# A transformer block on one core: the query and key biases by element loads in place of matmuls and a copy

## What was changed

Four loads on ScalarE's queue write the four columns of biases, one element of 4 bytes at a time, from device memory into the bias row of `wqk`. They stand behind the load of the third stage's patches and ahead of ScalarE's first computation. The matmuls that turned the biases, ScalarE's copy of the row and the waits between them are gone. The first keys wait for the four loads; the turn of the output weights now has the wait for `small` that stood ahead of the bias matmuls.

```diff
@@ ScalarE
-            def copy_bias():
-                sc.wait_ge(pe_bias, 1)
-                sc.activation(wqk[C:C + 1, 1], biasB[C:C + 1, 0:2 * D], ACT.Copy).then_inc(bias_copied, 1)
...
             sc.dma_start(x_sb[:, 1], x_in[1]).then_inc(in_x[2], 16)
+            for j, (a, n) in enumerate(((0, P), (P, P), (2 * P, D - P), (P + D, D - P))):
+                sc.dma_start(wqk[C:C + 1, 1, a:a + n].unsqueeze(2), small_in[0:n, P + j:P + j + 1].unsqueeze(0), allow_slow_non_contiguous=True).then_inc(in_bqk, 16)
             clear_values(0)
             clear_values(1)
-            copy_bias()
             copy_woT()
@@ TensorE
             def project_patches(s):
                 pe.wait_ge(in_x[s], 16)
                 if s == 2:
-                    pe.wait_ge(bias_copied, 1)
                     pe.wait_ge(woT_copied, 1)
...
-            def turn_biases():
-                pe.wait_ge(in_small, 16)
-                for j, (a, n) in enumerate(((0, P), (P, P), (2 * P, D - P), (P + D, D - P))):
-                    last = pe.matmul(biasB[C:C + 1, a:a + n], bqk[0:n, j:j + 1], ident[0:n, 0:n], start=True, stop=True)
-                last.then_inc(pe_bias, 1)
...
             def turn_wout():
+                pe.wait_ge(in_small, 16)
                 pe.wait_ge(in_wox, 32)
...
                 else:
                     pe.wait_ge(in_wqk, 16)
+                    pe.wait_ge(in_bqk, 64)
                 project_tokens(s, kaB, 1).then_inc(pe_ka, 1)
...
             project_second()
-            turn_biases()
             turn_wout()
```

More of the change, by code:

```diff
@@ L120, in vit_block @@
         idleB = ps[:, 2, 0:P]
-        clsTB, biasB, meanB, woTB, trB = ps[:, 2], ps[:, 5], ps[:, 0], ps[:, 5], ps[:, 1]
+        clsTB, meanB, woTB, trB = ps[:, 2], ps[:, 0], ps[:, 5], ps[:, 1]
         vclsB, w2B = ps[:, 1], ps[:, 5]
@@ L139, in vit_block @@
         in_first = [sem(f"in_first{i}") for i in range(len(FIRST))]
-        in_small, in_pos, in_cls, in_wqk = sem("in_small"), sem("in_pos"), sem("in_cls"), sem("in_wqk")
+        in_bqk, in_small, in_pos, in_cls, in_wqk = sem("in_bqk"), sem("in_small"), sem("in_pos"), sem("in_cls"), sem("in_wqk")
         in_wvx, in_wox, in_wnode = sem("in_wvx"), sem("in_wox"), sem("in_wnode")
@@ L144, in vit_block @@
         out_done, pool_out_done = sem("out_done"), sem("pool_out_done")
-        pe_h, pe_bias, pe_hcT, pe_hT = sem("pe_h"), sem("pe_bias"), sem("pe_hcT"), sem("pe_hT")
+        pe_h, pe_hcT, pe_hT = sem("pe_h"), sem("pe_hcT"), sem("pe_hT")
         pe_woT, pe_mean, pe_w2, pe_vcls = sem("pe_woT"), sem("pe_mean"), sem("pe_w2"), sem("pe_vcls")
@@ L150, in vit_block @@
         pe_cT, pe_fin = sem("pe_cT"), sem("pe_fin")
-        bias_copied, hcT_copied, hT_copied, woT_copied = sem("bias_copied"), sem("hcT_copied"), sem("hT_copied"), sem("woT_copied")
+        hcT_copied, hT_copied, woT_copied = sem("hcT_copied"), sem("hT_copied"), sem("woT_copied")
         kcls_copied, qk_copied, v_copied, lg_ready = sem("kcls_copied"), sem("qk_copied"), sem("v_copied"), sem("lg_ready")
```

## The program it belongs to

```python
h = _L0_tok_ref(x, W, b, pos_emb)                       # 64 images, 16 patches, 192 features
h = concatenate([cls_tok, h], axis=1)                   # 17 tokens per image
qkv = einsum('bne,fe->bnf', layernorm(h), w_qkv) + b_qkv
q, k, v = split into 12 heads of 16
attn = softmax(einsum('bhqd,bhkd->bhqk', q * 16 ** -0.5, k) + 1.0)
out = einsum('bhqk,bhkd->bhqd', attn, v)                # heads joined again
h = h + einsum('bne,fe->bnf', out, w_out) + b_out
h = h + fff(layernorm(h), weights_in, weights_out)      # tree of depth 11
```

## Baseline

| | |
|---|---|
| time, median of 3 runs | 82.63 us (82.28 to 82.83) |
| the profiled execution | 82.21 us, span 80.4 us |
| TensorE matmul busy | 74.0 us (92% of the span) |
| VectorE busy | 49.2 us (61%) |
| ScalarE busy | 35.3 us (44%) |
| the chain that ended last, by engine | TensorE 76%, VectorE 9%, DMA 6% |
| granted TensorE clock | 0.993 |

### One profiled run, no edit

How to read it: one execution, slowest core, us unless ns; L and a number is a source line. 1 busy time by engine, 2 the same in 40 slices (tenths; PEclk the granted TensorE clock), 3 DMA queues, 4 the chain that set the end, 5 groups by cost and what they waited for, 6 DMA issues and landing times.

```text
span 80.4 us, 2496 instructions
## 1 busy us (share of the span) xinstructions
PE 74.0 (92%) x1021; PEld 63.9 (79%) x1021; DVE 49.2 (61%) x146; ACT 35.3 (44%) x80; POOL 14.1 (18%) x46
## 2 busy tenths in 40 slices
PE   4998999999999999999999999999999899998800
PEld 4978996898889999889877899879897698686400
DVE  4700398902789052797678548885385876999610
ACT  0069970800004904807941964268765564113100
POOL 2000017310004304000000000000033822761150
PEclk9999999999999999999999999999999999999997
DMA  1999999910030450023540003045443000000673
GB/s 11 309 412 316 300 333 323 361 39 0 0 107 13 43 50 7 9 101 32 50 116 6 8 0 106 0 41 53 44 42 37 0 8 0 0 0 4 135 174 103
DMA packets 17166, 7.42 MB, mean 92 GB/s; under 512 B 13746, under 2 KB 16292, under 8 KB 17156
## 3 DMA queue, kind: packets, MB, share of 16 engines
q1 hardware_dynamic: 16116, 4.86, 27.7%
q10 hardware_dynamic: 960, 2.26, 8.4%
q0 software_dynamic: 80, 0.15, 0.6%
HBM read 5.62 MB, written 1.65 MB: 90 GB/s over the span
## 4 chain that ended last, share of the span: by engine, by line
PE 76%; DVE 9%; DMA 6%; issue 1%; POOL 1%; ACT 1%; POOLq 1%; SPq 0%
PE ps L834 13%; PE ps L763 10%; PE ps L897 8%; PE ps L828 8%; DMA first<-first_in 6%; PE ps L868 6%; PE ps L917 6%; PE ps L881 5%; PE ps L751 5%; PE ps L912 4%; PE ps L743 4%; PE ps L817 2%; DVE stats L482 2%; PE ps L808 1%; PE ps L775 1%
## 5 line engine op out<-in xcount | busy, mean ns | idle before, releaser
L834 PE MATMUL ps<-hnT,wqk 96*128 96x256 f32 (+3 forms) x48 | 11.5, 382 | 0.0
L834 PEld LDWEIGHTS ps<-hnT,wqk 96*128 96x128 f32 (+1 forms) x48 | 8.8, 189 | 1.4 <-issue 0.3
L370 ACT ACTIVATE kdb<-ps,small 64x256 f32<-64x256 f32 x16 | 6.2, 465 | 7.9 <-PE ps L834 7.9
L763 PE MATMUL ps<-first,x_sb 128*128 128x192 f32 x48 | 8.3, 329 | 0.0
L287 POOL TENSOR_TENSOR rstd<-ve,mhalf 128x2 f32<-128x2 f32 (+1 forms) x4 | 3.0, 744 | 28.1 <-DVE ve L491 28.1
L763 PEld LDWEIGHTS ps<-first,x_sb 128*128 128x128 f32 x48 | 7.8, 196 | 0.1
L278 POOL TENSOR_TENSOR rstd<-ve,mhalf 128x2 f32<-128x2 f32 (+1 forms) x5 | 3.4, 682 | 24.8 <-DVE ve L491 24.8
L736 PE MATMUL ps<-idle 128*128 128x128 f32 x38 | 6.7, 338 | 1.0 <-DVE idle L642 1.0
L897 PE MATMUL ps<-vd,pT 102*32 102x102 f32 x256 | 7.3, 254 | 0.2 <-ACT pT L392 0.2
L736 PEld LDWEIGHTS ps<-idle 128*128 128x128 f32 x38 | 6.1, 246 | 1.6 <-DVE idle L642 1.0
L897 PEld LDWEIGHTS ps<-vd,pT 102*32 102x32 f32 x256 | 5.5, 109 | 1.7 <-issue 1.4
(11 more groups left out here) (118 smaller groups left out, 131.9 us busy)
## 6 DMA issues: line engine op xcount, KB each, us to landing
x_sb<-x_in ACTq DMA_DIRECT2D x1, 768.0 KB, 9.9
x_sb<-x_in SPq DMA_DIRECT2D x1, 768.0 KB, 11.3
v_scratch<-v_sb SPq DMA_DIRECT2D x4, 192.0 KB, 2.1
vd<-v_scratch SPq DMA_DIRECT2D x24, 32.0 KB, 2.8
out_patch<-fin SPq DMA_DIRECT2D x6, 96.0 KB, 2.3
first<-first_in ACTq DMA_DIRECT2D x1, 448.0 KB, 5.8
first<-first_in SPq DMA_DIRECT2D x1, 448.0 KB, 5.2
x_sb<-x_in SPq DMA_DIRECT2D x1, 384.0 KB, 7.1
```

The lines of the kernel that those rows point to most:

```text
L370: sc.activation(patch_places(kdb[:, s, n]), by_image(qbB[64:P, 0:TOK]), ACT.Copy, scale=mask[0:64, n:n + 1])
L763: last = pe.matmul(embedB[s][:, t], patches[s][:, k, t:TOK:2], wtok[:, k], start=(k == 0), stop=(k == KC - 1))
L834: last = pe.matmul(dst[:, 0:n], wqk[0:C + c, c, col * P:(col + 1) * P], hnT[0:C + c, c, tokens(s):tokens(s) + n], start=(c == 0), stop=(c ...
```

## Measured

Faster: a run takes 1.1% less time than it did.

The changed kernel takes 81.34 us, the median of four runs (81.14 to 81.95), beside 82.45 us for the kernel before on the same chip. The ratio is 0.9886, with a 95% interval of 0.9845 to 0.9927: faster by 1.1%, and the interval doesn't reach 1. The profiled execution took 81.47 us with a span of 79.6 us, against 82.21 us and 80.4 us before.

What follows compares the result with a forecast made beforehand. The prediction took TensorE to bound the kernel where the change acts, with nothing but its own order ending last there. Removing the bias matmuls gave 82.63 - 0.84 = 81.8 us, with a range of 81.3 to 83.3 us.

Steps and rivals of the forecast that it cites:

- The size of the gain: Between second and third projection on TensorE: removing the eight bias matmuls takes away the 0.84 us they hold the chain.
- The start of the third projection: On TensorE, forecast to move from 15.47 to 14.63 us, with its patches there at about 14.0 us.
- ScalarE's later clears: Four more issues of about 0.60 us each push ScalarE's two clears by 2.4 us, to end at 13.87 us.
- The loads: Bias loads start behind the patches at about 14.0 us, land by 18 us; the first keys are due at 21.25 us.
- The rival of single elements that go through one after another until 26.0 us: Loads take six times 2.0 us behind the patches; keys stall 4.75 us, making 86.5 us; slower by over 1%: chance 0.21.
- That the gain reaches the end: All work after the first keys follows TensorE, so the whole 0.84 us should come off the kernel's time.

## Afterwards

### Why the prediction was right

The mechanism was right, and three of its sizes were off: the gain was put 0.14 us too small, the push on ScalarE 0.17 us too small, and the landing of the loads 1 us too early. None of them turned the outcome. The main cause: the eight bias matmuls stood in TensorE's order between the second and the third projection, where TensorE, the engine that ends last, waits for nobody, and their removal took 0.98 us out of that stretch (2.30 us to 1.32 us). With those matmuls put back alone, and ScalarE's copy still out, the stretch was 2.30 us and the time 82.23 us, 0.9974 of the kernel before with an interval that holds 1. With them three times over it was 3.98 us and the time 84.47 us, a ratio of 1.0229.

Point by point:

- **The time.** The prediction was 81.8 us, within 81.3 to 83.3 us, with the largest chance on faster by over 1%. Measured were 81.34 us and a ratio of 0.9886; later, beside other runs, 81.22 us and 0.9895. Both ratios are just over 1%, and their intervals reach to either side of it. The time lies 0.46 us under the forecast and just inside the range: 0.18 us since the kernel before was itself at 82.45 us where the prediction started from 82.63 us, and the rest from a gain of 1.11 us by the medians in place of 0.84 us. The interval of the ratio (a gain of 0.6 to 1.3 us) holds both gains, so it is partly luck that the time, this close to the edge, stayed inside.
- **The size of the gain.** The prediction took the 0.84 us that the chain of waits gives to the bias matmuls as the whole gain. This term was too small by 0.14 us: the stretch lost 0.98 us. The chain shows the rest as a shorter turn of the output weights behind them, 0.34 us in place of 0.47 us, and 0.47 us again when the matmuls were put back. By the starts of the matmuls most of it lies ahead of the bias matmuls: the first of them began 0.26 us after the last matmul of the projection, where the turn now begins 0.16 us after it, and the turn itself took 0.38 us to the start of the next step in place of 0.35 us. In the kernel before, TensorE's weight loads for the bias matmuls had idle stretches of 0.22 and 0.23 us ahead of them, the first of them at this place. Why they stood idle is open.
- **The start of the third projection.** Forecast for 14.63 us, it came at 15.00 us in the first profile of the changed kernel and at 14.68 us in a second one. In the first, the second projection had begun late (9.78 us, against 8.98 to 9.31 us in all other profiles, the one of the kernel before among them), because TensorE's clock rose late: the trace's list of clock levels starts with the rise to 2.4 GHz at 6.83 us in the first profile and at 5.60 us in the second, and the matmuls of the first projection start 0.32 us apart ahead of it and 0.16 us apart behind it. The Trainium skill, "TensorE: Matmul & The Clock Gate", section "What's actually happening", says that TensorE starts at half rate and that the moment at which it rises varies from run to run. The trace agrees: in the eight profiles the rise came between 3.92 and 6.83 us, though TensorE was busy from 1.04 us up to the rise in each. It doesn't follow the change, as the changed kernel alone had 6.83 and 5.60 us.
- **ScalarE's later clears.** The four new issues on its queue push back the two instructions with which ScalarE clears the array of values. They were put at 2.4 us and took 2.57 us. The copy of the turned output weights was forecast to end near 14.4 us, just in time; it ended at 14.54 us in the first profile and at 13.97 + 0.47 = 14.44 us in the second, 0.24 us ahead of the third projection.
- **The loads.** The prediction had the four loads of single elements landed by 18 us. Their last packets were seen before 17.5 us, but the landing that the keys wait for is at about 19.0 us (18.4 us in the second profile). It left 2.6 us ahead of the keys at 21.62 us. The rival of single elements that go through one after another until 26.0 us did not happen. The prediction's premise that they would start only at 14.0 us, behind the patches, is also off: of the 448 packets more on the queue, only 68 + 62 + 120 + 11 = 261 were moved after 14 us.
- **That the gain reaches the end.** It did: 0.9 us by the two measured ratios (1.0% and 1.1% of 82.3 to 82.5 us), for 0.98 us in the stretch. The loads gave nothing back that could be measured. Without them the changed kernel had 0.9905, beside 0.9895 with them. A single pair of profiles shows it less well: in the second profile of the changed kernel the third projection starts 0.79 us earlier than in the kernel before, and the span is only 0.5 us shorter, while the first has 0.47 and 0.8 us.

What stays open is a cost of the loads of two or three tenths of a microsecond, which the intervals don't exclude, and how much a wait late in the kernel varies by itself. In two of the runs (without the loads, and with the matmuls three times) the chain of waits ran through a load of the last stage's values, which landed 3.41 and 3.70 us after its issue, and TensorE waited 0.3 and 0.6 us for it. In all eight profiles the longest issue of such a load took 0.86 to 1.81 us, beside a median of 0.63 us, and the last twelve issues took 8.14 to 9.88 us together. The two executions of the changed kernel have 1.39 and 1.80 us for the longest, so it differs without any change. What makes it long is open.

### What to carry to other kernels

A small reshuffle of constants on the engine that ends last cost its full time here, though it held 384 numbers; where the readers of the data come some microseconds later, slow loads of single elements may do it at no cost that is seen, as here. Before such a move, work out two deadlines: when the first reader of the data comes, and what the extra issues push on the engine that makes them (here 2.57 us of ScalarE, after which 0.24 us were left ahead of the third projection). When a step is taken out, count the stretch from the step ahead of it to the next long step, and not its own row alone. And before a difference between two profiles is put down to a change, look at when TensorE's clock rose in each, by the distance between the starts of its matmuls.

### What the runs showed of the hardware that was not expected

- 384 single elements of 4 bytes in four loads took 0.64 us each to issue, as much as a load of 768 KB (0.60 us), and landed by 19.0 us, issued between 4.7 and 6.7 us while the queues were full of other loads. In the five profiles with these loads, the last load of patches landed 12.1 to 12.3 us after its issue; in the three without them it was 11.3, 11.3 and 11.6 us. So these small packets delay a large load on the other queue by 0.5 to 1.0 us.
- Between the last packet of the element loads (before 17.5 us) and their landing (about 19.0 us) lay some 1.5 us in which their queue moved nothing; in the second profile of the changed kernel it was 1.2 us (last packet before 17.2 us, landing at 18.4 us).
- TensorE's clock rose to 2.4 GHz at 6.83 us in one execution of the changed kernel and at 5.60 us in another, and between 3.92 and 6.83 us in the eight profiles, though TensorE was busy from 1.04 us up to the rise in all of them. Ahead of the rise the column of the granted clock reads 1.00, because the trace has no entry there; the starts of equal matmuls, 0.32 us apart and then 0.16 us apart, show it. The late rise moved the second projection from 9.28 to 9.78 us. Where the clock rose by 4.86 us, the first projection reached its wait for data all the same, and the second started at 8.98 to 9.27 us. Half a microsecond of the start is thus noise that a single pair of profiles can hide or invent.
